# Query normalization moved from VectorE to POOL, with a new order of pieces in a software-pipelined Perceiver layer

### What does this kernel compute?

```python
x = x + cross_attention(layernorm(x), ctx, ctx, Wq, bq, Wk, bk, Wv, bv, Wo, bo)  # 16 heads of 16, softmax
x = x + causal_self_attention(layernorm(x), Wq, Wk, Wv, Wo)                      # 16 heads of 16
x = x + moe(layernorm(x), w_router, w_gate, w_down)  # 8 experts, top 2, capacity, one shared silu hidden layer
# x: (32, 64, 256) float32; ctx: (32, 1601, 256) float32; layernorm without gain: (x - mean) / sqrt(var + 1e-5)
```

### What does the change do?

POOL now applies the normalization of the queries, right after it has made the reciprocal deviations, and VectorE's piece NA is gone. The subtraction and multiplication are the same; POOL takes both factors from columns. The order of the pieces in SLOTS, the slots of the splits of the context (CUTS: the last group of the next batch from slot 4 to 7, the first group of the batch after it from 6 to 9), the slot of the deviations (4 to 5) and the slots of several put-off parts of the tail are new.

```diff
--- before.py
+++ after.py
@@ -52,7 +52,7 @@
 
 
 S0, S1, T, M, XT, Q = ("S0",), ("S1",), ("T",), ("M",), ("XT",), ("Q",)
-NS, NA = ("NS",), ("NA",)
+NS = ("NS",)
 D0, D1, D2 = (("D", n) for n in range(3))
 
 
@@ -73,27 +73,27 @@
 
 
 SLOTS = [
-    [D0, D1, D2, k_(0, 0), T, S0, S1, k_(0, 1), v_(0)],
-    [D0, S0, D1, D2, a_(0, 0), a_(0, 1), S1, a_(0, 2), T],
-    [a_(0, 3), D0, S0, a_(0, 4), D1, S1, D2, T],
-    [S0, v_(1), D0, a_(0, 5), S1, a_(0, 6), D1, k_(1, 0), D2, a_(0, 7), T],
-    [D0, S0, D1, k_(1, 1), S1, a_(1, 0), v_(2), a_(1, 1), pv_(0), a_(1, 2), D2, a_(1, 3), T],
-    [S0, D0, v_(3), D1, D2, T, NS, a_(1, 4), S1, a_(1, 5)],
+    [D0, D1, k_(0, 0), k_(0, 1), D2, S0, S1, T, v_(0)],
+    [a_(0, 0), S0, D0, D1, D2, S1, a_(0, 1), T, a_(0, 2)],
+    [D0, a_(0, 3), D1, S0, D2, a_(0, 4), T, S1],
+    [v_(1), D0, S0, a_(0, 5), D1, a_(0, 6), D2, S1, k_(1, 0), T],
+    [a_(0, 7), S0, S1, D0, D1, k_(1, 1), a_(1, 0), v_(2), D2, a_(1, 1), pv_(0), a_(1, 2), a_(1, 3), T],
+    [D0, v_(3), S0, NS, D1, D2, a_(1, 4), T, a_(1, 5), S1],
     [a_(1, 6), D0, D1, D2, S0, k_(2, 0), a_(1, 7), k_(2, 1), S1, pv_(1), T],
-    [D0, D1, a_(2, 0), v_(4), a_(2, 1), S0, D2, a_(2, 2), S1, a_(2, 3), a_(2, 4), T],
-    [D0, v_(5), k_(3, 0), S0, a_(2, 5), S1, NA, a_(2, 6), pv_(2), D1, a_(2, 7), D2, T],
-    [D0, a_(3, 0), k_(3, 1), v_(6), a_(3, 1), S0, D1, a_(3, 2), D2, T, S1, a_(3, 3)],
-    [D0, v_(7), a_(3, 4), a_(3, 5), D1, S0, S1, a_(3, 6), a_(3, 7), D2, T],
-    [D0, S0, D1, S1, XT, D2, M, T],
-    [S0, D0, Q, D1, S1, pv_(3), D2, T],
+    [D0, D1, a_(2, 0), D2, v_(4), a_(2, 1), a_(2, 2), S0, S1, a_(2, 3), a_(2, 4), T],
+    [S0, D0, k_(3, 0), a_(2, 5), a_(2, 6), S1, D1, pv_(2), a_(2, 7), D2, v_(5), T],
+    [D0, a_(3, 0), k_(3, 1), v_(6), a_(3, 1), D1, a_(3, 2), D2, S0, T, a_(3, 3), S1],
+    [D0, v_(7), a_(3, 4), a_(3, 5), D1, S0, S1, a_(3, 6), D2, a_(3, 7), T],
+    [D0, D1, S0, S1, D2, XT, M, T, Q],
+    [S0, D0, S1, pv_(3), D1, D2, T],
 ]
 
 
 PV_TILES = [(0, 1, 2), (3, 4, 5), (6, 7, 8), (9, 10, 11, 12)]
 
 
-CUTS = {t: [] for t in range(TILES)} | {3: [(1, 2)], 4: [(1, 3)], 6: [(2, 0)], 10: [(2, 1)]}
-RSTD_SLOT = 4
+CUTS = {t: [] for t in range(TILES)} | {3: [(1, 2)], 7: [(1, 3)], 9: [(2, 0)], 10: [(2, 1)]}
+RSTD_SLOT = 5
 
 
 
@@ -118,8 +118,8 @@
 T_SLOT = dict(zip(T_PE, [0, 1, 2, 3, 4, 5, 6, 7, 9, 10, 11, 12, 13, 14, 15, 17, 18, 21, 22, 23, 24]))
 
 PUT_OFF = {"xbo": ("o_turned", 1, 2), "xn2": ("cross_out", 1, 1), "p": ("s1", 1, 1), "ssum": ("p_turned0", 2,
-           2), "xn3": ("self_out", 1, 0), "gates": ("router", 1, 1), "sig0": ("hidden", 1, 0), "sig1":
-           ("hidden", 1, 1), "sig2": ("hidden", 3, 0), "sig3": ("hidden", 3, 0), "hid": ("hidden", 3, 2)}
+           2), "xn3": ("self_out", 1, 1), "gates": ("router", 2, 2), "sig0": ("hidden", 1, 1), "sig1":
+           ("hidden", 1, 2), "sig2": ("hidden", 2, 1), "sig3": ("hidden", 3, 0), "hid": ("hidden", 3, 1)}
 
 T_DRAIN = {
     "o_turned": ("dve", "on"), "on_turned": ("act", "onT1"), "cross_out": ("dve", "x1"),
@@ -512,6 +512,9 @@
                     if qprep and t == RSTD_SLOT:
                         pool.wait_ge(q_norm_step, b * 4 + 11)
                         rstd(q_rstd, xq_mv, TQ)
+                        pool.wait_ge(q_rstd, b + 3)
+                        g.tensor_scalar(xq[:], xq[:], xq_mv[:, 0:1], xq_mv[:, 3:4], ALU.subtract,
+                                        ALU.mult).then_inc(q_norm_step, 1)
                     if tail:
                         for j in range(3):
                             for n in put_off_to(c, t, j):
@@ -735,12 +738,6 @@
                 v.bn_aggr(xq_mv[:, 0:2], xq_stat[:]).then_inc(q_norm_step, 1)
                 dve.wait_ge(q_norm_step, b * 4 + 2)
                 v.tensor_scalar(xq_mv[:, 2:3], xq_mv[:, 1:2], EPS, None, ALU.add).then_inc(q_norm_step, 1)
-
-            def norm_apply(b):
-                dve.wait_ge(q_rstd, b + 1)
-                v.scalar_tensor_tensor(out=xq[:], in0=xq[:], scalar=xq_mv[:, 0:1],
-                                       in1=xq_mv[:, 3:4].to_broadcast([TQ, C]), op0=ALU.subtract,
-                                       op1=ALU.mult).then_inc(q_norm_step, 1)
 
             def xt_part(b):
                 dve.wait_ge(q_filled, b * 2 + 1)
@@ -878,8 +875,6 @@
                             max_part(b + 1)
                     elif it == NS and qprep:
                         norm_stats(b + 2)
-                    elif it == NA and qprep:
-                        norm_apply(b + 2)
                     elif it[0] == "XT" and qprep:
                         xt_part(b + 2)
                     elif it[0] == "Q" and qprep:
```

### Where does the old version spend its time?

One profiled execution on the slowest core, in us unless ns is written; L12 is line 12 of the kernel. 1 busy time (PEld: TensorE's weight loads), 2 busy tenths in 40 slices (PEclk: granted clock), 3 DMA queues, 4 the chain that ended last, 5 costly groups with the idle time before them and its releaser, 6 DMA issues.

```text
span 2050.0 us, 57808 instructions
## 1 busy us (share of the span) xinstructions
PE 1944.6 (95%) x24672; PEld 1680.0 (82%) x24672; DVE 1154.8 (56%) x2420; ACT 850.0 (41%) x1595; POOL 599.5 (29%) x563
## 2 busy tenths in 40 slices
PE   5999999999999999999999999999999999999965
PEld 4898888888898878888888897878888788897843
DVE  4555646556565565646556565556646556564522
ACT  3454444344443434444344443434434343453510
POOL 4233322232332323333232322323233232332100
PEclk9999999999999999999999999999999999999987
DMA  5886545455465535645455564535645554554300
GB/s 143 209 212 149 133 110 141 106 120 136 121 143 125 123 95 144 146 110 128 118 120 124 123 145 121 131 93 138 147 114 125 124 122 113 134 135 118 76 6 3
DMA packets 184862, 252.16 MB, mean 123 GB/s; under 512 B 19616, under 2 KB 183840, under 8 KB 184096
## 3 DMA queue, kind: packets, MB, share of 16 engines
q1 hardware_dynamic: 180000, 244.27, 49.8%
q10 hardware_dynamic: 4608, 4.20, 0.6%
HBM read 63.61 MB, written 2.10 MB: 32 GB/s over the span
## 4 chain that ended last, share of the span: by engine, by line
PE 79%; DVE 7%; DMA 5%; SPq 3%; POOL 2%; issue 2%; ACT 1%; POOLq 0%; DVEq 0%; ACTq 0%
PE yz_ps L939 23%; PE x_ps L945 17%; PE s_ps L988 8%; PE s_ps L989 8%; PE yz_ps L971 8%; PE o_ps L1004 7%; DMA ctx_raw<-in_ctx_t 4%; SPq L379 3%; PE x_ps L1068 2%; PE x_ps L1086 1%; DVE xq L741 1%; PE yz_ps L945 1%; DVE maxima L721 1%; PE x_ps L1043 1%; DVE k_lo L714 1%
## 5 line engine op out<-in xcount | busy, mean ns | idle before, releaser
L721 DVE TENSOR_REDUCE maxima<-yz_ps 128x1 f32<-128x384 f32 (+1 forms) x1024 | 556.6, 569 | 249.5 <-PE yz_ps L971 234.0
L580 ACT ACTIVATE probs<-s_ps 128x512 f32<-128x512 f32 (+1 forms) x832 | 481.3, 596 | 352.8 <-PE s_ps L989 343.9
L988 PE MATMUL s_ps<-q_pair,k_pair 128*128 128x256 f32 (+1 forms) x1664 | 465.2, 303 | 0.0
L989 PE MATMUL s_ps<-q_max,k_one 65*128 65x256 f32 (+1 forms) x1664 | 432.1, 283 | 0.0
L498 POOL CAST ctx_hi<-ctx_raw 128x768 fp32r<-128x768 f32 (+1 forms) x128 | 109.2, 853 | 934.7 <-PE yz_ps L939 667.9
L971 PE MATMUL yz_ps<-k_hi,q_hi 128*128 128x384 f32 (+1 forms) x1024 | 343.0, 370 | 18.3 <-DVE k_lo L714 14.9
L989 PEld LDWEIGHTS s_ps<-q_max,k_one 65*128 65x128 f32 (+1 forms) x1664 | 310.0, 186 | 14.5 <-issue 12.1
L988 PEld LDWEIGHTS s_ps<-q_pair,k_pair 128*128 128x128 f32 (+1 forms) x1664 | 309.9, 186 | 13.7 <-issue 11.0
L592 ACT ACTIVATE k_hi<-yz_ps,bk 128x384 fp32r<-128x384 f32 (+1 forms) x256 | 152.2, 595 | 315.5 <-PE yz_ps L939 305.5
L714 DVE SCALAR_TENSOR_TENSOR k_lo<-yz_ps,bk,k_hi 128x384 fp32r<-128x384 f32 (+1 forms) x256 | 162.3, 634 | 200.7 <-ACT k_hi L592 196.6
L616 ACT ACTIVATE v_sb<-yz_ps 128x256 f32<-128x256 f32 (+2 forms) x296 | 134.8, 470 | 297.5 <-PE yz_ps L939 290.8
(11 more groups left out here) (135 smaller groups left out, 2353.5 us busy)
## 6 DMA issues: line engine op xcount, KB each, us to landing
ctx_raw<-in_ctx_t SPq DMA_DIRECT2D x96, 384.0 KB, 4.5
k_pair<-k_hi SPq DMA_DIRECT2D x192, 192.0 KB, 3.9
k_pair<-k_lo SPq DMA_DIRECT2D x192, 192.0 KB, 4.0
k_one<-k_hi SPq DMA_DIRECT2D x192, 192.0 KB, 4.1
q_pair<-q_hi SPq DMA_DIRECT2D x128, 128.0 KB, 3.0
ctx_raw<-in_ctx_t SPq DMA_DIRECT2D x32, 449.0 KB, 4.9
k_pair<-k_hi SPq DMA_DIRECT2D x64, 224.5 KB, 4.2
k_pair<-k_lo SPq DMA_DIRECT2D x64, 224.5 KB, 4.7
```

The source lines that it names most:

```text
L580: s.activation(probs[n % PROBS][0:r, m * 512:(m + 1) * 512], s_ps[(2 * n + m) % 3][0:r, :], ACT.Exp).then_inc(probs_ready, 1)
L721: v.tensor_reduce(maxima[:, gr, j:j + 1], yz(b - 1, a_(gr, j))[:, 0:real_cols(gr)], AX.X, ALU.max).then_inc(a_reduced, 1)
L988: mm(o, k_pair[:, m, hf, cols], q_pair[c][:, m, hf], start=True, stop=False)
L989: ins = mm(o, k_one[:, m, hf, cols], q_max[c][:, m, hf], start=False, stop=True)
```

### How fast was the old version?

| | before |
|---|---|
| median of 3 runs | 2053.3 us (2051.39 to 2055.23) |
| profiled execution, its own time | 2051.78 us |
| its span | 2050.0 us |
| TensorE matmuls busy | 1944.6 us (95%) |
| VectorE busy | 1154.8 us (56%) |
| ScalarE busy | 850.0 us (41%) |
| POOL busy | 599.5 us (29%) |
| granted TensorE clock, mean | 0.986 |

### What happened to the run time?

New time over old: 0.9827, so faster.

The changed kernel took 2017.6 us (median of 4 runs, 2014.22 to 2018.69) against 2052.35 us for the kernel before beside it: 34.7 us less, a ratio of 0.9827 with a 95% interval of 0.9809 to 0.9845. The forecast was 2042 us with a range of 2028 to 2054.

The account below looks back on a forecast made before the run. The prediction took TensorE to bound the kernel, busy 489.49 of 500 us. From 2053.3 us it took 7 us (hidden product) and 10 us (VectorE's waits), less 6 us for new waits: 11 us off, 2042 us, range 2028 to 2054.

Parts of the forecast that it names:

- The bound of some 39 us: TensorE, first pair's work to last tail: reordering can win only its idle time, 10.5 us in 500, some 39 us in all.
- The hidden product, put at 7 us: TensorE's wait for POOL's product of the hidden layer, 5.9 us in 1500, goes whole once the context's split follows it: 7 us.
- VectorE's two waits: TensorE's waits for a maximum and a low half of the keys, 28 us: about 10 us goes with VectorE's normalization.
- while it has time to spare: POOL takes on the normalization that VectorE loses, one per batch, as POOL has time to spare; no separate size given.
- 6 us set against new waits: Allowance against the 17 us won: pieces filling the same ring of buffers stand closer in places, costing 6 us.
- The slower end, 2073 us: Packed maxima stall TensorE 0.97 us in each of 30 batches, gains half won: about 2073 us; chance of slower 0.12.

### Why was the prediction wrong: the right waits, sized too small, and one moved operation left out?

**Main cause.** The kernel before lost about 3 us of TensorE's time in each 122.5 us pair of batches to two holds on VectorE and a smaller one on POOL, and the change removed all three. VectorE's normalization of the queries stood just ahead of the one maximum that freed a buffer for TensorE's next keys: with it moved to POOL alone the kernel took 2033.98 us against 2052.64, 18.7 us less. The gates' chain of small operations stood ahead of a low half of the keys: with the chain alone put later the kernel took 2034.41 us, 18.2 us less. POOL's split of the next context stood ahead of the hidden product: with the splits alone put later, 2044.79 us, 7.9 us less. All three on the old order gave 2006.23 us, 46.4 us less. The new order of the pieces then gives back part of that: the changed kernel with the old order put back took 2004.0 us, the changed kernel itself 2017.6 us.

Both holds on VectorE were long because POOL worked at the same time: the normalization took up to 1.91 us there and 0.47 us at its shortest, the multiplication in the gates' chain 1.21 us and 0.23 us. With the splits alone put later, the normalization kept its place but took 0.68 us instead of 1.62 in a step of an even batch, and the weight load's wait behind it fell from 1.32 us to 0.39. For the gates' chain no run separates its place from its length.

**The bound of some 39 us on what any reordering can win.** It came from the time without a running matmul, 10.5 us in 500. It is too low: three edits won 46.4 us. A row of matmuls counts a stall only from the modelled end of the matmul before, which overlaps the next one: one hold is 0.97 us in the matmuls' row and 1.32 us in the weight load's row. With the old order put back in the changed kernel, a pair became 3.4 us shorter (122.5 to 119.06 us), while the matmuls' idle time in it fell by 2.2 us (10.5 to 1.45 us in 500).

**The hidden product, put at 7 us by taking its whole wait away.** The size was near, 7.9 us with the splits alone put later, but that is luck. That kernel lost the wait for the hidden product (5.9 us in 1500), as forecast, and also the matmuls' wait for a maximum (12.6 us), because the normalization became shorter; and it gained 10.8 us of the wait for a low half of the keys, because a split now ran beside the sigmoid's addition. The split that the prediction had moving one slot moved three, from 6 to 9, to the slot behind the product's.

**VectorE's two waits, of whose 28 us a third, 10 us, was to go.** This is the step that failed most. Both waits of VectorE went whole, and the two holds behind them were worth 18.7 and 18.2 us. The normalization was named rightly as standing between two maxima, but its worth was guessed as a share of all waits instead of followed to the one piece that waited for it. The other hold, the gates' chain, was in the diff as two digits (from one slot after the router and its second mark to two slots and the third) and was not weighed at all.

**POOL takes the normalization on "while it has time to spare".** True (636.1 us busy of 2015) but not needed for the gain. With the normalization left on VectorE and moved only one place, behind the maximum, the kernel took 2032.38 us against 2054.44 beside it, 22.1 us less. What cost was a stretched operation at that place, not VectorE's load.

**6 us set against new waits, where pieces that fill the same ring of buffers stand closer.** The 6 us had no row behind them. The sign was right, the size was under half: the order gave back 13.6 us. The mechanism was not seen: the weight load waits 0.5 us in 1500 for maxima in the changed kernel and 5.0 us with the old order put back, so its loss does not show in waits for the pieces' buffers. Of the 13.6 us, some 9 lie in the steady pairs, and which neighbours make them was not found; some 4 lie behind them, where the profiled execution of the changed kernel had a granted clock of 0.80 for 17 us.

**The slower end, 2073 us.** TensorE waiting once more for packed maxima did not happen: in the changed kernel the matmuls' wait for a maximum is absent in the steady part, and the weight load's is 0.5 us in 1500.

### What carries over to other kernels?

In engines that work in a fixed order, weigh an operation by what stands behind it: follow the wait that ended last to the operation it waited for, and look at what that engine did just before. Moving the intruder one place, behind the operation that frees a buffer, can be worth as much as giving it to another engine (22.1 and 18.7 us here). Look also at what makes the intruder long: here it was another engine's work beside it, and with that moved away the hold nearly went with the intruder still in its place. When a change has several parts, each hold can be priced alone by its wait per turn times the number of turns (20 and 21 us by the trace, 18.7 and 18.2 us measured), and a new order deserves a run of its own, for it can give back what the other parts won.

### What did the runs show of the hardware that was not expected?

Some of VectorE's operations on SBUF stretch while POOL computes, and by factors. Line of the gates' multiplication (128 x 8) in the kernel before (min/median/max ns):

```profile
L794 DVE TENSOR_SCALAR gate<-gate,gcol x16: 231/1209/1209, 227.7 to 2012.9; 128x8 f32<-128x8 f32 x16
```

And in the changed kernel:

```profile
L791 DVE TENSOR_SCALAR gate<-gate,gcol x16: 231/232/233, 230.5 to 1977.2; 128x8 f32<-128x8 f32 x16
```

Timeline of POOL in the kernel before, at the multiplication that ran from 717.36 to 718.57 us:

```profile
716.70 1.84 POOL L500 TENSOR_TENSOR ctx_lo<-ctx_raw,ctx_hi 128x768 fp32r<-128x768 f32 x1
```

POOL's operation ends at 718.54 us, and VectorE's 0.03 us later. The sigmoid's addition went the same way, from 419 to 1914 ns on the mean, when the splits alone were put later and one of them ran beside it. The maxima, which read PSUM, kept to 536 to 627 ns in the whole kernel before. The Trainium skill states a reason in "GPSIMD Engine Reference", section 1, Specifications: POOL shares its SBUF interfaces with VectorE and contends with VectorE's instructions that run in a two-port performance mode or have two SBUF inputs. The trace agrees for the second kind: the normalization, with two SBUF inputs, took between 466 and 1908 ns before.

Given to POOL, the normalization takes 1.22 us each time, as this line of the changed kernel shows:

```profile
L516 POOL TENSOR_SCALAR xq<-xq,xq_mv x32: 1217/1219/1222, 12.2 to 1793.8; 64x256 f32<-64x256 f32 x32
```

So POOL is slower at it than VectorE at its shortest (466 ns), and steady, where VectorE was stretched by POOL's other work.
